# Weighing gathered rows in later slots, three per tile, with drains on VectorE, in a product-key memory layer

## The edit

The slots in which a tile's rows are weighed move later, by 2 to 11. The twelve sums of a tile are done four in each of three slots instead of four and eight in two. On slots that are not a multiple of four, the sums go ahead of the selection step. The product `oT` of the attention moves from step 16 to step 18 of 20. VectorE gets a `drain` (it waits until what it has in flight has ended) behind each mask, each of the three rank comparisons of a dense head and each four sums.

```diff
--- before.py
+++ after.py
@@ -30,7 +30,7 @@
 PHASES = (("d", 0), ("g", 0), ("d", 1), ("g", 1), ("d", 2), ("d", 3), ("g", 2), ("d", 4))
 ATTENDS = (("d", 3, 1), ("g", 2, 1), ("d", 4, 1), ("d", 0, 0), ("d", 1, 0), ("g", 0, 0), ("d", 2, 0), ("g", 1, 0))
 LEAD = 57
-WEIGH = (6, 23, 39, 54, 71, 86, 108, 123, 136)
+WEIGH = (8, 25, 42, 59, 77, 93, 112, 130, 147)
 COMMON = (("top", 6), ("cut", 6), ("top2", 6), ("cand", 1), ("idx2", 1), ("best", 3))
 AFTER = (("cand1", 3), ("best2", 3), ("cand2", 3), ("picked", 1))
 STAGES = {"d": COMMON + AFTER + (("place", 1), ("key", 1), ("near", 3), ("shift", 1), ("near8", 3), ("near4", 1), ("near2", 1)),
@@ -1182,6 +1182,7 @@
                         after_step("key")
                     nc.vector.tensor_tensor(near[:, t].rearrange("p (a k) r -> p a k r", a=2), key_of[:],
                                             key[:, t].unsqueeze(2).broadcast_to([128, 2, NK, TOP]), ALU.bitwise_xor).then_inc(s["step"], 1)
+                    dve.drain()
                 if sub == 14:
                     dve.wait_ge(s["ln"], dense(i, e, 1))
                     nc.vector.tensor_tensor(shift[:], val[:, :, 0, 0], ln_total[:], ALU.add).then_inc(s["step"], 1)
@@ -1268,20 +1269,21 @@
                     after_step("g_inv")
                     nc.vector.tensor_tensor(share[j][:], weight[:].bitcast(f32), g_inv[:].unsqueeze(2).broadcast_to([128, TILES, TOP]), ALU.mult)
 
-            def weigh(i, g, t, half):
+            def weigh(i, g, t, third):
                 j = g % NG
-                if half == 0:
+                if third == 0:
                     dve.wait_ge(s["scaled"], i * (6 * NG) + (3 * g + t + 1))
-                for r in ((4,), (8, 12))[half]:
-                    for y in range(4):
-                        if r > 4 and y % 2 == 0:
-                            dve.wait_ge(s["summed"], 8 * (3 * g + t) + r - 8 + y + 2)
-                        last = nc.vector.scalar_tensor_tensor(out=part[t][:, y, :], in0=rows[t][:, r + y, :], scalar=share[j][:, t, r + y:r + y + 1],
-                                                              in1=part[t][:, y, :], op0=ALU.mult, op1=ALU.add)
-                        if r < 12:
-                            last.then_inc(s["summed"], 1)
-                if half == 1:
+                r = 4 * third + 4
+                for y in range(4):
+                    if third and y % 2 == 0:
+                        dve.wait_ge(s["summed"], 8 * (3 * g + t) + 4 * third - 4 + y + 2)
+                    last = nc.vector.scalar_tensor_tensor(out=part[t][:, y, :], in0=rows[t][:, r + y, :], scalar=share[j][:, t, r + y:r + y + 1],
+                                                          in1=part[t][:, y, :], op0=ALU.mult, op1=ALU.add)
+                    if third < 2:
+                        last.then_inc(s["summed"], 1)
+                if third == 2:
                     last.then_inc(s["weighed"], 1)
+                dve.drain()
 
             def mask(i, e, m):
 
@@ -1307,7 +1310,7 @@
                 if sub == 7:
                     dve.wait_ge(s["negmax2"], n + 1)
                     nc.vector.tensor_tensor(negmax[:, :, 1], negmax[:, :, 1], negmax[:, :, 2], ALU.min).then_inc(s["negmax"], 1)
-                if sub == 16:
+                if sub == 18:
                     dve.wait_ge(s["inv_sums"], n + 1)
                     dve.wait_ge(d_o, i * (32 * HEADS) + 16 * (m + 1))
                     nc.vector.tensor_tensor(oT[:], Ck[0:C, 0:ATT], inv_sums[:], ALU.mult).then_inc(s["o_sb"], 1)
@@ -1336,11 +1339,14 @@
                         if c % GROUP == 0:
                             mask(i, e + (c // GROUP + 2) // GROUPS, (c // GROUP + 2) % GROUPS)
                         attend(i, q * HEADS + slot // PHASE, slot % PHASE)
-                        select(i, *selecting(q, slot))
-                        for y in range(2):
+                        if c % GROUP == 0:
+                            select(i, *selecting(q, slot))
+                        for y in range(3):
                             if slot - y in WEIGH:
                                 w = WEIGH.index(slot - y)
                                 weigh(i, q * NG + w // 3, w % 3, y)
+                        if c % GROUP:
+                            select(i, *selecting(q, slot))
 
                 dve.drain()
                 dve.wait_ge(s["step"], step(2, 2, "near4"))
```

## The computation

```python
q = (x @ Wq) * 64 ** -0.5                        # 8 heads of 64
sim = einsum("pbnhd,pkhd->pbnhk", x @ Wq_pk, pk_keys)   # two halves, 64 keys each
scores, idx = top_k(sim, 16)                     # of each half
score = scores[0][..., :, None] + scores[1][..., None, :]    # 256 candidates
final_scores, pick = top_k(score, 16)            # and the softmax of these 16
k = einsum("bnhk,bnhkd->bnhd", final_scores, keys_table[ind])
v = einsum("bnhk,bnhkd->bnhd", final_scores, values_table[ind])
out = causal_softmax(q @ k.T) @ v                # within a sequence
h = h + out @ Wo
```

## The kernel as it stood

| | |
|---|---|
| time, median of 3 runs | 6018.2 us |
| profiled execution, and its span | 6009.31 us, 6007.6 us |
| TensorE (PE) busy | 5134.1 us, 85% |
| VectorE (DVE) busy | 4739.9 us, 79% |
| ScalarE (ACT) busy | 3069.8 us, 51% |
| GpSimd (POOL) busy | 4018.8 us, 67% |
| gathers of rows on GpSimd | 3168, 4005.5 us busy, mean 1264 ns |
| masks on VectorE | 882, 831.9 us busy, mean 943 ns |
| weighed sums on VectorE | 2376, 653.7 us busy, mean 340 ns |
| rank comparisons (near) on VectorE | 336, 399.1 us busy, mean 1213 ns |

### One profiled run, no edit

The page is one execution under the profiler, slowest core; times in us unless marked ns, Lnnn a source line. Parts: engine busy times, 40 slices in busy tenths (PEclk is TensorE's granted clock), DMA queues, the critical chain, the costliest instruction groups (busy, mean ns, idle before and its releaser), DMA issues. The chain is left out here.

```text
span 6007.6 us, 112456 instructions
## 1 busy us (share of the span) xinstructions
PE 5134.1 (85%) x27121; PEld 3392.4 (56%) x27121; DVE 4739.9 (79%) x22539; ACT 3069.8 (51%) x7946; POOL 4018.8 (67%) x3206
## 2 busy tenths in 40 slices
PE   5547888898988988988899888898988889988978
PEld 3434555555555655555555555565555555555547
DVE  4568888888878987888788888887888878888860
ACT  2324555555555655555555555555555555555540
POOL 0007787787877877878778777787787877877830
PEclk7558999999999999999999999999999999999985
DMA  3015655555655656555555565555555655556534
GB/s 85 16 46 139 156 151 143 159 151 145 158 137 151 162 142 159 154 150 151 144 151 153 147 162 143 152 158 146 145 154 147 160 137 154 154 139 164 150 105 146
DMA packets 525578, 850.97 MB, mean 142 GB/s; under 512 B 218349, under 2 KB 400305, under 8 KB 510705
## 3 DMA queue, kind: packets, MB, share of 16 engines
q1 hardware_dynamic: 423537, 635.61, 39.8%
q0 software_dynamic: 101376, 207.82, 13.0%
HBM read 726.37 MB, written 79.00 MB: 134 GB/s over the span
## 5 line engine op out<-in xcount | busy, mean ns | idle before, releaser
L809 POOL DMA_INDIRECT rows<-tabg,row_of x3168 | 4005.5, 1264 | 1746.4 <-issue 1398.4
L923 PE MATMUL bank<-wt,tbl 128*128 128x384 f32 x7044 | 2938.3, 500 | 263.2 <-ACT wt L1080 262.3
L1080 ACT ACTIVATE wt<-bank 128x384 f32<-128x384 f32 x3520 | 1721.4, 490 | 1701.0 <-PE bank L952 1626.2
L923 PEld LDWEIGHTS bank<-wt,tbl 128*128 128x128 f32 x7044 | 1271.4, 195 | 527.2 <-ACT wt L1080 292.5
L948 PE MATMUL bank<-pairs,sel_score 128*128 128x384 f16 x3520 | 1171.0, 333 | 28.1 <-issue 22.4
L952 PE MATMUL bank<-drop,out 128*128 128x384 f16 x3520 | 1166.4, 331 | 5.6 <-DVE drop L1294 5.6
L1294 DVE TENSOR_TENSOR drop<-rep 128x1536 f16<-128x1536 f16 x882 | 831.9, 943 | 42.1 <-issue 30.8
L1279 DVE SCALAR_TENSOR_TENSOR part<-rows,share,part 128x128 f32<-128x128 f32 x2376 | 653.7, 340 | 50.1 <-ACT part L1050 49.3
L952 PEld LDWEIGHTS bank<-drop,out 128*128 128x128 f16 x3520 | 351.3, 100 | 491.9 <-issue 470.2
L948 PEld LDWEIGHTS bank<-pairs,sel_score 128*128 128x128 f16 x3520 | 362.2, 103 | 317.9 <-issue 58.9
L1313 DVE TENSOR_TENSOR oT<-bank,inv_sums 64x396 f32<-64x396 f32 x179 | 100.5, 561 | 557.5 <-ACT inv_sums L1042 554.2
(11 more groups left out here) (188 smaller groups left out, 6635.1 us busy)
## 6 DMA issues: line engine op xcount, KB each, us to landing
tbl<-in_table SPq DMA_DIRECT2D x448, 512.0 KB
rep<-rk_d SPq DMA_DIRECT2D x444, 384.0 KB
rows<-tabg,row_of POOLq DMA_INDIRECT x3168
pairs<-split SPq DMA_DIRECT2D x888, 48.0 KB
rep<-rk_d SPq DMA_DIRECT2D x444, 48.0 KB
kv_d<-kv_s SPq DMA_DIRECT2D x111, 192.0 KB
kT<-kv_d SPq DMA_DIRECT2D x180, 99.0 KB
ya<-yT_d SPq DMA_DIRECT2D x180, 99.0 KB
```

The source lines that it names most:

```text
L809: pool.indirect_dma_start(rows[t][:, r, :], None, tabg[x], bass.IndirectOffsetOnAxis(ap=row_of[x][:, t, r:r + 1], axis=0)).then_inc(d_rows ...
L923: last = nc.tensor.matmul(kv_b[p][:, 0:BLK], tbl[p][:, c, :], wt[c % 4][:], start=(c == 0), stop=(c == CHUNKS - 1))
L1080: nc.scalar.activation(wt[c % 4][:], score_b[c % 3][:, 0:BLK], ACT.Exp).then_inc(s["probs"], 1)
```

## Expected

No engine was taken as full: all hold each other up in program order, TensorE busiest (85%), GpSimd close behind. Sum: 6018 - 200 (row waits) - 60 (oT) + 90 (drains) = about 5850 us; predicted 5855, range 5760 to 5965.

## Measured

The edit saved 4.4% of the run time.

The changed kernel took 5754.9 us (median of 4 runs, 5751.3 to 5759.8) against 6017.0 us: a ratio of 0.9563, interval 0.9547 to 0.958. It is 262 us faster; 163 had been forecast, and the time lies just under the range.

The account below looks back on a forecast made before the run.

Parts of the forecast that it names:

- That the waits for rows would go, and pull TensorE's wait for ScalarE's weights `wt` with them: ScalarE reaches for rows 3 to 16 us later; most of its 440.1 us wait and TensorE's 262.3 should go.
- The size of that, counted as 200 us out of 262.3: At TensorE's wait for wt, 262.3 us before: 200 us were counted as saved by the later slots.
- its 144 gathers a block only just fit: GpSimd: 144 gathers, 1.26 us busy plus 0.30 issue each, about 226 us of a 241 us block.
- the other two terms: On VectorE: 60 us gained by earlier ranks from the later oT, 90 us lost to drains.
- That the drains cost, 90 us on the path: VectorE: 0.11 us a drain, some 200 us in all, of which 90 us reach TensorE through ranks and sums.
- the 0.03 read behind a needed result: VectorE: an instruction needing another's result began 0.03 us after its end; used to estimate a drain at 0.11 us.
- the third to a half that had been assumed: Share of the drains' some 200 us on VectorE let through to TensorE, as VectorE idles 21% of the span: 90 us.
- That drains let the gathers end sooner: GpSimd's longest gathers (3867 ns against a median of 947) might end sooner; a little help, given no size.
- That moving `oT` is worth 60 us: VectorE, which waited 554.2 us for inv_sums at oT, does other work first; ranks come earlier, about 60 us.
- The rival to the slower side: VectorE becomes the limit, all 200 us of drains reach the ranks, only 100 us come off: 6120 us; chance of slower 0.10.

## Afterwards

### Why the prediction was right in direction and too small

**The main cause.** ScalarE no longer reaches for the gathered rows before they have landed. With the later slots, the sums in thirds and their new place beside the selection alone (no drains, `oT` where it was) the kernel took 5625.8 us, 387 us less than the 6013 before; ScalarE's wait for rows fell from 440.1 us to 50.5 and TensorE's wait for ScalarE's weights from 262.3 to 10.8. The later `oT` on top of that cost 16 us (5641.4) and the drains 114 more (5754.9): the three steps add up to the 258 us between 6013 and the changed kernel. List of slots, thirds and place were not run apart without drains; with the drains in, the list alone was worth 74 us.

The wait for rows tells the time only as long as it is what holds the engines up. Without drains, in the new slots and with the later `oT`, GpSimd's gathers run back to back and set the time: there ScalarE waited 223.2 us for rows in the kernel of 5641.4 us. With drains alone in the old slots it waited 0.3 us, and the kernel took 5820.6, as GpSimd stood 682.8 us for VectorE's list of rows.

**That the waits for rows would go, and pull TensorE's wait for ScalarE's weights `wt` with them:** right, in the whole change to 0 and to 2.6 us. A second way to the same end bears it out: drains alone in the kernel before brought ScalarE's wait for rows to 0.3 us by shorter gathers, and made the kernel 193 us faster.

**The size of that, counted as 200 us out of 262.3:** this is the step that failed. The later slots with the thirds bring 387 us alone. The 262.3 us were taken as the ceiling, and TensorE's busy time as fixed. In the profiles with slots alone against before, TensorE's idle time fell from 873.5 to 616.0 us (258 us less, about what the wait was), and its busy time from 5134.1 to 5008.2 (126 us less) for the same 27121 matmuls: the mean table matmul took 490 ns instead of 500, at a granted clock of 0.938 instead of 0.914. Behind every stand of more than 5 us between 480 and 5800 us of the trace before, TensorE restarts at 1.2 GHz instead of 2.4; around one stand of 7.76 us the granted clocks of two stretches of 10 us were 0.62 and 0.87. A removed wait gives back that too. For the whole change the parts are 189 us of idle and 65 us of busy time. Seen from GpSimd, the prediction said that its 144 gathers a block only just fit, but left out that it stood 348.0 us for VectorE's list of rows; of these 44.6 are left in the kernel with the slots and thirds alone. This term was 187 us too small; that the whole forecast, 163 us faster against a measured 262, is only 99 us off is in part luck, as the other two terms, forecast as a loss of 30 us together, lost 129.

**That the drains cost, 90 us on the path:** right in sign, 114 us measured in the changed kernel. The price of one was under-sized, 0.11 us against a measured 0.17, as the instruction behind a drain starts 0.09 us after the end of the one before it and not the 0.03 read behind a needed result; so 308 us on VectorE rather than 200, and 37% of that reached the end, inside the third to a half that had been assumed. But the prediction treated it as a constant. In the kernel before, the same drains made it 193 us faster, because there the late rows were the limit and the drains shorten the gathers (mean 1264 ns to 1097). In the new slots late rows no longer set the time, with or without drains, and only the price is left.

**That drains let the gathers end sooner:** right as a mechanism of this chip, mentioned as a small help and left out of the sum. In the changed kernel the drains took 337 us off GpSimd's gathers (3658.4 us with them, 3995.4 without), of which the kernel gained nothing: with them GpSimd waited 446.5 us for VectorE's list, without them not at all, and the version without drains is faster. A gather that started while VectorE was idle took 0.94 us in the mean in every version; beside the weighed sums it took 1.92 us before and 1.04 with drains alone. The Trainium skill, page "SBUF — State Buffer", section "Who interferes with whom", says that a VectorE instruction with two SBUF inputs contends with a GpSimd instruction that reads SBUF. Masks, comparisons and sums here have two such inputs and a gather reads its row numbers from SBUF; the means with and without drains agree with that, but no run here watched the port itself.

**That moving `oT` is worth 60 us:** wrong as a term by itself. Alone in the kernel before it made the kernel 94 us slower (6106.7 us); without drains in the new slots it costs 16 us (5641.4 against 5625.8); with drains it is worth 116 us (5871.0 against 5754.9). The runs fit this reading: the 554.2 us of waiting were idle time of an engine that did not set the end, and count only once the drains have made VectorE tight. In the changed kernel VectorE is busy for 85% of the span, with the drains' 0.09 us gaps on top (163 us, 3%). The later `oT` also has a price that the prediction did not see, longer gathers (mean 1306 ns against 1264, 131 us in all, when moved alone). It sits beside VectorE's steps that halve the compared ranks: gathers started there took 1.01 us in the mean before and 2.62 with `oT` moved alone, and 2.37 in the changed kernel, where these steps have no drain behind them. A drain there was not tried.

**The rival to the slower side,** all of the drains' time reaching the ranks: did not come about; TensorE's wait for ranks rose only from 207.0 to 248.5 us.

**Still open:** the new slots are 50 us slower than the old ones when the drains are in and `oT` stays at step 16 (5871.0 against 5820.6), with the sums in thirds in the first only; TensorE waited 48 us longer for ranks there (347.5 against 299.2) and GpSimd 34 us longer for its list (716.9 against 682.8), but what in VectorE's order makes the difference was not tested.

### What to carry to other kernels

Place a consumer in program order where its data has landed with margin: a wait at the head of an in-order engine stops everything behind it, and its worth is the stand plus the slower clock that follows. A term such as "a drain costs x" or "this wait costs y" belongs to one bottleneck; test each part alone and in the presence of the others, since here each of the three parts helped in one setting and hurt in another. Idle time of an engine in front of a wait is no gain until that engine is short of time.

### What the runs showed of the hardware

- A `drain` behind a VectorE instruction moves the next start by 0.17 us (from 0.08 us before its end to 0.09 after).
- Drains behind VectorE's two-input instructions shorten GpSimd's indirect gathers: mean 1264 to 1097 ns in one schedule, 1261 to 1155 in the other, with a median that stays at 945 to 947 ns; the longest fell from 3867 to 2307 and from 6177 to 3083 ns. Beside the halving steps, which have no drain, they take 2.37 us in the changed kernel.
- A gather that starts while VectorE is idle takes 0.94 us in the mean in every version, one that starts beside the weighed sums 1.92 in the kernel before and 1.04 with drains, and a single one lasted 6.96 us beside a run of two-input instructions.
- Around a stand of 7.76 us TensorE's granted clock was 0.62 of full speed in one stretch of 10 us (most of the stand and the restart) and 0.87 in the next, then 1.00 again.
